# Second mixture of experts in one loop, with row statistics taken in attention

## What was changed

In attention, the row sums, the negated means and the sums of squares of the rows of `H` are taken for each sequence as it is finished, and kept in `minus_mean` and `var`. The blocks for all rows ahead of the experts' loop are gone. The root of the variances is taken once, and the loop itself does the rest for later sequences: norm and sum into `H` three sequences ahead (GpSimd), turn and scores two ahead (TensorE, ScalarE), choice, gates and their parts one ahead (VectorE, ScalarE, GpSimd). The softmax of two is computed as a Tanh of the gap of the logits. The small operations stand between the gates' products of a sequence.

```diff
-def edge_attention(nc, w, H):
+def edge_attention(nc, w, H, minus_mean, var):
...
+        total, centred, squares = s.one("total", [P, C]), s.one("centred", [P, C, D]), s.one("squares", [P, C, D])
...
+        totaled, meant, moved, squared, spread = (s.counter(n) for n in ("totaled", "meant", "moved", "squared", "spread"))
...
+                    if step == 8 and live(i, k - 4):
+                        wait(act, moved, through(i, k - 4))
+                        wait(act, spread, before(i, k - 4))
+                        nc.scalar.activation(squares[:], centred[:], ACT.Square).then_inc(squared, 1)
...
         @block.gpsimd
         def _(pool):
             def slot(i, k):
+                if live(i, k - 4):
+                    at = ds(before(i, k - 4) * C, C)
+                    wait(pool, meant, through(i, k - 4))
+                    wait(pool, squared, before(i, k - 4))
+                    pool.sem_inc(passed, 1)
+                    nc.gpsimd.tensor_tensor(centred[:], H[:, at, :], minus_mean[:, at].unsqueeze(2).to_broadcast([P, C, D]),
+                                            ALU.add).then_inc(moved, 1)
                 if live(i, k + 1):
                     wait(pool, qk_mid, through(i, k + 1))
                     nc.gpsimd.tensor_tensor(parts[:, 2, :], rest[:], parts[:, 1, :], ALU.subtract).then_inc(qk_low, 1)
...
                         g0 = before(i, k - 4) * C
                         vec.tensor_tensor(rows3(H, g0, C), rows3(H, g0, C),
                                           ps_m[:, 0:C * D].rearrange("p (c d) -> p c d", d=D), ALU.add).then_inc(added, 1)
+                    if step == 1 and live(i, k - 4):
+                        wait(vec, added, through(i, k - 4))
+                        vec.sem_inc(passed, 1)
+                        vec.tensor_reduce(total[:], rows3(H, before(i, k - 4) * C, C), AX.X, ALU.add).then_inc(totaled, 1)
+                    if step == 2 and live(i, k - 4):
+                        wait(vec, totaled, through(i, k - 4))
+                        vec.tensor_scalar(minus_mean[:, ds(before(i, k - 4) * C, C)], total[:], -1.0 / D, None,
+                                          ALU.mult).then_inc(meant, 1)
+                    if step == 9 and live(i, k - 4):
+                        wait(vec, squared, through(i, k - 4))
+                        vec.sem_inc(passed, 1)
+                        vec.tensor_reduce(var[:, ds(before(i, k - 4) * C, C)], squares[:], AX.X, ALU.add).then_inc(spread, 1)
...
             pipe.run(vec, slot)
-def gelu_experts(nc, w, H, out):
+def gelu_experts(nc, w, H, minus_mean, var, out):
...
-            T = ctx.enter_context(nc.sbuf_tensor("moe_T", [P, G, D], F32))
-            logits = ctx.enter_context(nc.sbuf_tensor("moe_logits", [P, G, E1], F32))
-            route = ctx.enter_context(nc.sbuf_tensor("moe_route", [D + 1, E1], F32))
-            clear(nc, "moe_route", route[D:D + 1, :])
-            load(nc, "moe_route_w", [(route[0:D, :], w["router_columns"])])
-            layer_norm(nc, "ln_m", H, T, 1e-5)
-            router(nc, w, "moe", T, xT, {"logits": logits, "weights": route}, E1)
-            add_rows(nc, "moe_tokens", H, T)
-            comb = ctx.enter_context(nc.sbuf_tensor("moe_comb", [P, G, E1], F32))
-            top_two(nc, w, "moe_top", logits, comb, E1, False)
-            gate_parts(nc, "moe_parts", comb, gates, E1, False)
-
-        with ExitStack() as ctx:
...
+        pipe = Slots(4, -3, 4, SEQS - 4, SEQS + 1)
+        live, before, through = pipe.live, pipe.before, pipe.through
+        PICKS, PART_STEPS = 16, 4
+        @block.gpsimd
+            def norm(i, k):
+                at = rows_of(i, k)
+                wait(pool, normed, before(i, k))
+                pool.sem_inc(passed, 1)
+                nc.gpsimd.tensor_tensor(moved[:], H[:, at, :], minus_mean[:, at].unsqueeze(2).to_broadcast([P, C, D]),
+                                        ALU.add).then_inc(centred, 1)
+                wait(pool, centred, through(i, k))
+                wait(pool, x_turned, before(i, k - 1))
+                wait(pool, kept, before(i, k - 1))
+                pool.sem_inc(passed, 1)
+                nc.gpsimd.tensor_tensor(tokens[k % 2][:], moved[:], rstd[:, at].unsqueeze(2).to_broadcast([P, C, D]),
+                                        ALU.mult).then_inc(normed, 1)
+            def keep(i, k):
+                wait(pool, normed, through(i, k))
+                pool.sem_inc(passed, 1)
+                nc.gpsimd.tensor_tensor(H[:, rows_of(i, k), :], H[:, rows_of(i, k), :], tokens[k % 2][:],
+                                        ALU.add).then_inc(kept, 1)
+            def part(i, k):
...
+                nc.gpsimd.tensor_copy(rounded[0][:], comb[p][:]).then_inc(parting, 1)
...
+            def slot(i, k):
+                if live(i, k + 3):
+                    norm(i, k + 3)
+                if live(i, k + 1):
+                    part(i, k + 1)
+                if live(i, k + 3):
+                    keep(i, k + 3)
+        @block.tensor
+            def turn_x(i, k):
+                wait(pe, normed, through(i, k))
+                wait(pe, logits_ready, before(i, k))
+                pe.sem_inc(passed, 1)
+                for c in range(C):
+                    last = nc.tensor.transpose(ps_x[0:D, c * P:(c + 1) * P], tokens[k % 2][:, c, :], w["ident"][:])
+                last.then_inc(x_turned, 1)
+            def score(i, k):
+                wait(pe, x_ready, through(i, k))
+                pe.sem_inc(passed, 1)
+                for c in range(C):
+                    last = nc.tensor.matmul(ps_l[:, c, :], x[k % 4][0:D, c * P:(c + 1) * P], route[:],
+                                            start=True, stop=True)
+                last.then_inc(scored, 1)
...
+            def slot(i, k):
+                if live(i, k):
+                    first_layers(i, k, 0)
+                    spread_gates(i, k, 0)
+                if live(i, k + 2):
+                    turn_x(i, k + 2)
+                if live(i, k):
+                    spread_gates(i, k, 1)
+                if live(i, k - 1):
+                    output_halves(i, k - 1)
+                if live(i, k):
+                    first_layers(i, k, 2)
+                if live(i, k + 2):
+                    score(i, k + 2)
+                if live(i, k - 1):
+                    output(i, k - 1, 0)
+                if live(i, k):
+                    spread_gates(i, k, 2)
+                if live(i, k - 1):
+                    output(i, k - 1, 1)
+                    output(i, k - 1, 2)
+                if live(i, k):
+                    spread_gates(i, k, 3)
+                if live(i, k - 1):
+                    output(i, k - 1, 3)
+                if live(i, k + 1):
+                    turn_gates(i, k + 1)
+        @block.scalar
+            def gap_power(i, k):
+                wait(act, gapped, through(i, k))
+                nc.scalar.activation(share[:], gap[:], ACT.Tanh, scale=0.5).then_inc(powered, 1)
+            def x_out(i, k):
+                wait(act, x_turned, through(i, k))
+                wait(act, first, before(i, k - 3) * pairs)
+                act.sem_inc(passed, 1)
+                nc.scalar.activation(x[k % 4][0:D, :], ps_x[0:D, :], ACT.Copy)
+                nc.scalar.activation(x[k % 4][D:P, :], ps_x[0:D, :], ACT.Copy).then_inc(x_ready, 1)
+            def slot(i, k):
+                for q in range(pairs):
                     if live(i, k):
+                        wait(act, first, before(i, k) * pairs + q + 1)
+                        if q == 0:
+                            wait(act, gated, before(i, k - 1) * pairs)
+                        nc.scalar.activation(h[q][k % 2][:], ps_1[q % 2][:], ACT.Gelu, bias=b1[:, q:q + 1]).then_inc(gelus, 1)
+                    if q == 0 and live(i, k + 1):
+                        gap_power(i, k + 1)
+                    if q == 1:
+                        if live(i, k + 2):
+                            x_out(i, k + 2)
+                        if live(i, k - 1):
                             wait(act, halved, through(i, k - 1))
                             wait(act, out_done, before(i, k - 1))
                             nc.scalar.activation(halves[:], ps_e[:], ACT.Copy).then_inc(halves_ready, 1)
+                if live(i, k + 1):
+                    wait(act, gT_ready, through(i, k + 1))
+                    wait(act, spread, before(i, k) * pairs)
+                    nc.scalar.activation(gb[(k + 1) % 2][:], gT[(k + 1) % 2][:], ACT.Copy).then_inc(gb_ready, 1)
+            act.wait_ge(ready, past(1))
+            nc.scalar.activation(rstd[:], var[:], ACT.Ln, scale=1.0 / D, bias=eps[:]).then_inc(rooting, 1)
+            act.wait_ge(rooting, past(1))
+            nc.scalar.activation(rstd[:], rstd[:], ACT.Exp, scale=-0.5).then_inc(rooted, 1)
+            pipe.run(act, slot)
+        @block.vector
+            def over(stat):
+                return stat[:].unsqueeze(2).to_broadcast([P, C, E1])
```

(272 more changed lines are left out.)

127 lines of the change are left out of this document (removed).

## The computation

```python
def _moe(tokens, router_w, w1, b1, w2, b2):
    logits = tokens @ router_w.T
    probs = jax.nn.softmax(logits, axis=-1)
    rw, re = jax.lax.top_k(probs, TOP_K)
    rw = rw / jnp.maximum(rw.sum(-1, keepdims=True), 1e-12)
    combine = jnp.zeros((N, E)).at[jnp.arange(N)[:, None], re].set(rw)
    out = tokens
    for e in range(E):
        h = jax.nn.gelu(tokens @ w1[e] + b1[e], approximate=False)
        out = out + combine[:, e:e + 1] * (h @ w2[e] + b2[e])
    return out
...
h = h + _L1_attn_ref(_layernorm(h, axis=-1), ...)
h = h + _L1_ffn_ref(_layernorm(h, axis=-1), ...)
```

## The kernel as it stood

| | |
|---|---|
| time, median of 3 | 6162.62 us (6156.78 to 6164.96) |
| the profiled execution's own time | 6158.71 us |
| its span in the profile | 6156.9 us |
| busy: TensorE, VectorE, ScalarE, GpSimd | 75%, 77%, 66%, 57% |
| granted clock of TensorE, mean | 0.918 |

### Profiler output for the unedited kernel

One profiled execution on the slowest core, in us unless ns is written; L12 is line 12 of the kernel. 1 busy time (PEld: TensorE's weight loads), 2 busy tenths in 40 slices (PEclk: granted clock), 3 DMA queues, 4 the chain that ended last, 5 costly groups with the idle time before them and its releaser, 6 DMA issues. The chain is left out here.

```text
span 6156.9 us, 70881 instructions
## 1 busy us (share of the span) xinstructions
PE 4596.6 (75%) x16963; PEld 2061.0 (33%) x16963; DVE 4716.4 (77%) x4235; ACT 4043.8 (66%) x5165; POOL 3530.4 (57%) x1847
## 2 busy tenths in 40 slices
PE   8901746688777788777887778757982999998578
PEld 5600212233333333333333333333330333343423
DVE  6778659999999999999999999733225777775543
ACT  2211658888888888888888888623541677776334
POOL 4413449999999999999999999700001000000011
PEclk9999869999999999999999999957995899999589
DMA  3300553333233332333323332200001333231000
GB/s 65 58 31 34 185 205 105 110 108 113 98 112 114 111 106 99 114 113 115 106 99 114 113 114 92 72 29 4 0 0 58 82 73 83 71 83 29 0 14 16
DMA packets 196809, 500.16 MB, mean 81 GB/s; under 512 B 49847, under 2 KB 85840, under 8 KB 190872
## 3 DMA queue, kind: packets, MB, share of 16 engines
q1 hardware_dynamic: 185624, 482.07, 24.5%
q0 software_dynamic: 6272, 9.98, 1.4%
q10 hardware_dynamic: 4588, 4.59, 0.2%
HBM read 395.07 MB, written 101.47 MB: 81 GB/s over the span
## 5 line engine op out<-in xcount | busy, mean ns | idle before, releaser
L1214 POOL TENSOR_TENSOR scan_hg<-scan_h,scan_guard 128x1024 f32<-128x1024 f32 x768 | 1800.0, 2357 | 37.2 <-DVE scan_h L1295 7.1
L1295 DVE TENSOR_TENSOR_SCAN scan_h<-scan_decay,scan_ps_b 128x1024 f32<-128x1024 f32 x768 | 1751.8, 2281 | 26.0
L961 PE MATMUL scan_ps_y<-scan_ch,ident 128*128 128x512 f32 x3072 | 1508.3, 615 | 27.0 <-issue 14.8
L1221 POOL TENSOR_TENSOR scan_ch<-scan_hg,scan_c_rows 128x1024 f32<-128x1024 f32 x512 | 1206.7, 2357 | 0.0
L1188 ACT ACTIVATE scan_guard<-scan_after,scan_bias,scan_A 128x1024 f32<-128x1024 f32 x768 | 918.7, 1235 | 306.5 <-POOL scan_hg L1214 303.1
L931 PE MATMUL scan_ps_b<-scan_bc,scan_sel 96*128 96x512 bf16 x1536 | 472.1, 389 | 698.9 <-DVE scan_h L1295 630.4
L1289 DVE TENSOR_TENSOR scan_ps_b<-scan_du,scan_ps_b 128x1024 f32<-128x1024 f32 x768 | 926.3, 1206 | 6.1 <-PE scan_ps_b L931 3.6
L1182 ACT ACTIVATE scan_decay<-scan_delta,scan_A 128x1022 f32<-128x1022 f32 x768 | 829.1, 1138 | 80.8 <-DVE scan_h L1295 68.1
L2252 DVE TENSOR_REDUCE attn_peaks<-attn_ps_row 128x2 f32<-128x1024 f32 x512 | 622.6, 1224 | 221.9 <-PE attn_ps_row L2068 209.0
L961 PEld LDWEIGHTS scan_ps_y<-scan_ch,ident 128*128 128x128 f32 x3072 | 602.5, 197 | 564.1 <-issue 461.9
L2210 ACT ACTIVATE attn_probs<-attn_ps_col 128x512 f32<-128x512 f32 x1024 | 553.7, 593 | 227.4 <-PE attn_ps_col L2078 211.0
(11 more groups left out here) (378 smaller groups left out, 6824.2 us busy)
## 6 DMA issues: line engine op xcount, KB each, us to landing
scan_c_rows<-scratch_c SPq DMA_DIRECT2D x512, 512.0 KB, 3.7
scratch_q<-attn_parts SPq DMA_DIRECT2D x96, 192.0 KB, 3.0
attn_qs<-scratch_q SPq DMA_DIRECT2D x32, 576.0 KB
attn_ks<-scratch_k SPq DMA_DIRECT2D x96, 192.0 KB
scratch_bc<-pre_parts SPq DMA_DIRECT2D x16, 576.0 KB
target<-in_L_attn_edge_index SPq DMA_DIRECT2D x32, 256.0 KB, 3.7
scratch_u<-pre_u SPq DMA_DIRECT2D x16, 512.0 KB, 2.6
scratch_gate<-pre_gate SPq DMA_DIRECT2D x16, 512.0 KB, 3.4
```

The lines of the kernel that those rows point to most:

```text
L961: last = nc.tensor.matmul(ps_y[:, q, :], w["ident"][:], ch[n % LAG][:, q, :], start=n == 0, stop=n == DST - 1)
L1214: nc.gpsimd.tensor_tensor(hg_of(n)[:], h[n % H_RING][:], guard[n % RING][:], ALU.mult).then_inc(multiplied, 1)
L1221: nc.gpsimd.tensor_tensor(ch[n % LAG][:], hg_of(n)[:], c_rows[c_slot(n)][:], ALU.mult).then_inc(pool_weighted, 1)
L1295: vec.tensor_tensor_scan(h[n % H_RING][:].rearrange("p s t -> p (s t)"), decay[n % RING][:].rearrange("p s t -> p (s t)"), ps_b[n % 2][:]. ...
```

## Expected

The prediction took the serial front as removable, a close chain of products, Gelus and gates to pace the loop, and TensorE to pace attention: 6162.6 - 185 + 54 + 14 + 6 = 6052 us, range 6010 to 6105 us.

## Timing with the edit

The kernel now needs 2.3% less time.

| | before | after |
|---|---|---|
| time, median | 6163.79 us (6156.78 to 6166.1) | 6019.91 us (6016.82 to 6023.57) |
| ratio, 95% interval | | 0.9769 (0.9752 to 0.9786) |
| span of the profiled execution | 6156.9 us | 6014.6 us |
| granted clock of TensorE, mean | 0.918 | 0.928 |

The account below looks back on a forecast made before the run.

Parts of the forecast that it names:

- Front: Ahead of the experts' loop: the second mixture's serial norm, router, choice and gate parts go away, -185 us.
- Longer fill: Before the experts' loop: three sequences ahead, root, norm, score, choice and parts run in series, about +14 us.
- Loop: Experts' loop: added small operations stretch each sequence from 8.52 to 10.2 us, 32 times 1.7, +54 us.
- Attention: In attention: two reductions, scale, subtraction and Square per sequence cost 0.2 us each, as TensorE sets the pace, +6 us.
- Tanh and Gelu reloading ScalarE's table in turn: Experts' loop: table reloads, and the chain also stretching to 14.5 us a sequence, give about 6190 us; chance 3 in 100.

## Afterwards

### Why the prediction was right in direction and range and wrong in its largest added term

The main cause of the 144 us is the serial front of the second mixture: norm, router, choice and gate parts of all 32 sequences, which ran one block after another while the experts' loop stood still. From the last sum of attention to the first copy of turned gates 196.6 us passed before and 32.2 us after. With this front alone left out of the old kernel the kernel took 5994.3 us, against 6159.4 us for the old kernel timed beside it, and its loop kept 8.42 us a sequence. All else is what the change gives back. The forecast of 6052 us was 32 us too high: within its range of 6010 to 6105 us, but with a term for the loop that was 37 us too large.

- **Front, forecast -185 us: right.** Left out by itself, with fills of 14.6 us in its place, it made the kernel 165.1 us faster; without the fills 13.1 us of the 196.6 stay, so it was worth 183.5 us.
- **Longer fill, forecast +14 us: about 19 us** (32.2 us, less the 13.1 us that stay without front or fill). Root, norm, turn, copies, scores and the first choice run in series there, each step waiting for the last, with two ScalarE table loads of 1.28 us among them. Another 3.6 us passed between the first copy of gates and the first eviction of the halves (13.8 us before, 17.4 after).
- **Loop, forecast 10.2 us a sequence and +54 us: measured 8.98 us, 0.53 us above the 8.45 us before, and +17 us. This is the step that failed.** The prediction followed one path (gate, second choice, Tanh, second Gelu, copies) and added its delays to the period. The delays were there: ScalarE waited 56.7 us for the choice in 250 us of the loop. But they fell where ScalarE had waited 79.0 us for the second layers before. Putting the Tanh behind the second Gelu and the copies took 48 us of that wait away and left the time at 6017.1 us against 6019.9 us. So the part of the path behind the Tanh, the second Gelu and the copies, had slack, and the delay there, which the forecast took as 2.5 us, did not lengthen the period.
- What sets the 0.53 us that the loop did lose is a tie. With the four score products cut to one the kernel took 6017.2 us. With six of the seventeen small VectorE operations dropped it took 6018.0 us. With both it took 5998.1 us and 8.39 us a sequence, less than the 8.45 us of the old loop. TensorE's queue (scores ahead of the third gate product) and the choice through Tanh, gate parts on GpSimd and their turn end within some tenths of a microsecond of each other.
- **Attention, forecast +6 us: none.** 945.5 us before, 943.1 us after, in two reductions, a scale, a subtraction and a Square more for each sequence. That TensorE sets the pace agrees with the traces: it was busy for 918.5 of 946 us before and for 916.6 of 943 us after, VectorE for 686.9 and 707.7 us. The statistics were not taken out by themselves, and the stretch varies by as much as the forecast 6 us: it took 945.5 and 949.1 us in two traces without them and 942.9 to 950.3 us in six traces with them. So a cost of that size is not seen, but one of a few microseconds is not excluded.
- **Tanh and Gelu reloading ScalarE's table in turn, the way to slower that had 3 in 100: did not happen.** The trace has one load of 1.28 us at the Gelu's line in the whole loop and none at the Tanh's. The Trainium skill's page "ScalarE: Activation LUTs", section "Table sets: the hidden batching unit", says that loads go by named sets of functions, and that calls within a set need one load; the trace agrees that Tanh beside Gelu cost none. That section gives about 2.7 us for a load. Here a load took 1.28 us, and from the end of the Ln to the start of the Exp, with the load between them, 1.32 us passed (5699.32 to 5700.64); the measurement decides.

The measured terms are -164.4 us for the stretch between attention and the loop, +20.2 us from there to the end, -2.4 us for attention and +4.4 us by which the untouched stages took longer in the profiled execution. But for rounding, they add up to the 142.3 us between the two spans.

### What to carry to other kernels

Here a block in which most engines idled stood ahead of a loop in which three of four engines idled for over half of the time. Leaving it out was worth nearly its whole length, and spreading its work into the loop gave back only 0.53 us a sequence. To price the work put in, don't add delays along one path: find for each new wait the wait that stood at that place before, and count only what exceeds it. If cutting one suspect moves nothing, cut the two that end nearest each other together before calling either innocent.

### What the runs showed of the hardware

With the four score products issued twice, TensorE had no idle time left between 5800 and 6000 us (busy 100.00 of 100 us twice), and yet its granted clock was 0.80 and 0.78 there, where it was 1.00 in the changed kernel with 94 and 93 us busy. The two levels are 1.2 and 2.4 GHz, so by estimate it spent about two fifths of the time at the lower. It went from one to the other and back while TensorE was busy throughout (5 us each; busy us with counts, then the granted clock, the share of DMA and GB/s):

```profile
5875.00:5880.00 5.00, 5.00 (x30) 4.05 (x31) 1.99 (x9) 2.59 (x5) 2.78 (x9) 0.81 0.00 0
5880.00:5885.00 5.00, 5.00 (x18) 2.06 (x19) 3.73 (x13) 1.32 (x2) 0.33 (x1) 0.51 0.12 26
5885.00:5890.00 5.00, 5.00 (x28) 2.55 (x28) 1.88 (x10) 3.69 (x7) 1.41 (x7) 1.00 0.00 0
```

In the timeline of that run, the four turns of the gates and the first layers behind them show it, against 0.60 and 1.13 us elsewhere:

```profile
5865.00 1.84 PE L2419 MATMUL moe_ps_x<-moe_route,moe_x 64*128 64x8 f32 x16
...
5868.20 1.06 PE L2444 MATMUL moe_ps_t<-ident,moe_cur 128*72 128x128 f32 x4
5869.19 2.08 PE L2429 MATMUL moe_ps<-moe_x,moe_w 64*128 64x512 f32 x4
```

Ahead of the slow ones stand 1.84 us of products of eight columns each and the short products of the output. The Trainium skill's page "TensorE: Matmul & The Clock Gate", section "What's actually happening", says that the clock is low by default and that activity releases it. Here a queue that the profile calls full did not hold it up. The ends of products in the profile are modelled, so its busy time is an estimate too. The added products are the one thing that differs between the two kernels; by what property of theirs the clock fell, no run shows.
